# A graph network on one NeuronCore: the search for edges cut into chunks, and the second linear pass multiplied 64 weight columns at a time

### What does this kernel compute?

```python
def _gin_conv(x, src, dst, W_a, b_a, W_b, b_b):
    agg = jax.ops.segment_sum(x[src], dst, num_segments=N)
    h = agg + x
    h = jax.nn.relu(h @ W_a + b_a)
    return h @ W_b + b_b
...
h = jax.nn.relu(_gin_conv(x, src, dst, W1, b1, W2, b2))
out = _gin_conv(h, src, dst, W3, b3, W4, b4)
```

### What does the change do?

Five things in one.

1. The search runs in chunks of four columns (EARLY). Chunk 0 alone is searched and turned into codes before gin1. The seven setup columns and `group_i` move to `xc`. The comparisons L2183 are moved: eight ahead of the counting, six behind it.
2. The codes of chunks 1 to 3 are made inside gin1's loop: POOL's 8 gathers each ahead of halves 0, 4 and 8, the eight steps `code_step` on DVE in turns 1, 5 and 9, eight PE transposes and eight DVE copies (`turn_late`, `late_column`) in turns 2 and 3, 6 and 7, 10 and 11. The split of x (`split_step`) moves into turn 0.
3. gin2's product is `piece_product_by_columns`: for each block three products of 64 columns, two of one array half and one of the other, in turn left and right.
4. gin2 has 22 units instead of 21 and 32 gathered halves instead of 36. Its gathers are written out instead of looped.
5. The last half of each pass gathers 13 tiles instead of 16 (`skipped`): the last three hold only padding.

```diff
+EARLY = 4
-NEAR_HALVES = {"gin1": 24, "gin2": 36, "gcn1": 22, "gcn2": 22}
+NEAR_HALVES = {"gin1": 24, "gin2": 32, "gcn1": 22, "gcn2": 22}
-DENSE_NODES = {"gin1": 9800, "gin2": 8400, "gcn1": PAIRS * PN, "gcn2": PAIRS * PN}
+DENSE_NODES = {"gin1": 9800, "gin2": 8800, "gcn1": PAIRS * PN, "gcn2": PAIRS * PN}
+TILES = -(-E // P)
+LATE = {q: (4 * q - 3, 4 * q - 2) for q in (1, 2, 3)}
...
+def skipped(p, k, close):
+
+    return ET - TILES if close and k == near_halves(p) - 1 else 0
...
+            rows_of_tiles(0, EARLY)
+            hold(pool, "pool", edges_known, 1)
+            edges_of_chunk(0)
+            hold(pool, "pool", firsts_known, 2)
+            rows_of_tiles(EARLY, KCOLS)
...
-                    for t in range(G):
+                    last = skipped(p, k, close) if isinstance(k, int) else 0
+                    for t in range(G - last):
...
+                        for q in LATE:
+                            if k == LATE[q][0] - 1:
+                                hold(pool, "pool", late_turned_ps, 2 * EARLY * (q - 1))
+                                edges_of_chunk(q)
                         half(k, k % ring, k // ring, near_idx)
...
+                def turn_late(q, n, k):
+
+                    if n == 0:
+                        hold(pe, "pe", grid_made, q + 1)
+                    m = 2 * EARLY * (q - 1) + n
+                    pe.wait_ge(late_turned, m)
+                    pe.wait_ge(added.sem, added.done(p, SUB * (SUBS * k + n % 6 // 2) + SUB - 1))
+                    part = chunk_code if n < EARLY else next(iter(chunk_edges(q)))
+                    nc.tensor.transpose(ps[:, 6, P:2 * P], part[:, n % EARLY, :], ident[:, :]).then_inc(late_turned_ps, 1)
...
+            def piece_product_by_columns(c, r, landed, bank):
+
+                hold(pe, "pe", piece_in[r], landed * 16)
+                pe.sem_inc(asked_pe, 1)
+                left, right = (ps[at_:at_ + HID, bank, 0:UN].rearrange("p (g n) -> p g n", g=UNIT) for at_ in (0, HID))
+                for t in range(c * HIS, min((c + 1) * HIS, NT)):
+                    got = piece(r)[:, :, (t - c * HIS) * PN:(t - c * HIS + 1) * PN]
+                    even = t % 2 == 0
+                    if not even:
+                        nc.tensor.matmul(right, low[:, t, :], got, start=False, stop=False)
+                    nc.tensor.matmul(left, high_mid[:, t, 0:HID], got, start=(t == 0), stop=(t == NT - 1))
+                    last = nc.tensor.matmul(right, high_mid[:, t, HID:P], got, start=(t == 0), stop=(t == NT - 1))
+                    if even:
+                        last = nc.tensor.matmul(left, low[:, t, :], got, start=False, stop=False)
+                last.then_inc(piece_used.sem, 1)
...
+                        for q in LATE:
+                            if turn == LATE[q][0] and b % 8 == 4 and b < 64:
+                                code_step(q, b // 8)
+                        for q, n in late_here(turn, b, 2):
+                            late_column(q, n)
                         if k is None:
+                            if b % 6 == 5 and b // 6 < 5:
+                                split_step(b // 6)
                             continue
...
+            dve.wait_ge(pairs_in, 32)
+            for d in range(PAIR_RING - 1):
+                close_sources(d)
+            dve.wait_ge(consts, 7)
+            link(v.tensor_copy(ident_b[:, :], ident[:, :]))
+            link(v.tensor_copy(group_f[:, :], group_i[:, :]))
+            close_sources(PAIR_RING - 1)
+            dve.wait_ge(xload, 16 * 4)
+            count_tiles(0, EARLY)
+            last_tiles(0, EARLY)
+            count_tiles(EARLY, 10)
+            first_edges(0, EARLY)
+            count_tiles(10, KCOLS)
+            last_tiles(EARLY, KCOLS)
+            for d in range(PAIR_RING, DIST):
+                close_sources(d)
```

More of the change, by code:

```diff
@@ L211, in build @@
         dst_less = nodes[:, grid_at + KCOLS * P:grid_at + 2 * KCOLS * P].rearrange("p (c e) -> p c e", e=P)
[L212 to L218, removed]
+        x_left = nodes[:, ROWB // 4:ROWB // 4 + NT * C].rearrange("p (t c) -> p t c", c=C)
         code_at = ROWB // 2
@@ L296, in build @@
         src_lo = carve(KCOLS * P)
+        late_at = at[0]
+        carve(2 * EARLY * P)
         at[0] = 0
@@ L557, in subs_after, with late_places, late_here, late_before @@
             return [divmod(m, SUBS) for m in range(first, last)]
+        def late_places(q):
+            return [(LATE[q][1] + n // 6, n % 6 // 2, n % 2, n) for n in range(2 * EARLY)]
+        def late_here(turn, at_, each):
+            return [(q, n) for q in LATE for t, s, u, n in late_places(q)
+                    if t == turn and at_ == (10 * s + 7 + 2 * u if each == 1 else 20 * s + 23 + 4 * u)]
+        def late_before(turn, f):
+            return sum((t, 10 * s + 7) < (turn, f) for q in LATE for t, s, u, n in late_places(q))
         def dense_blocks(e):
@@ L838, in gathers @@
                     hold(pool, "pool", near_idx_in, 16)
+                    hold(pool, "pool", edges_known, 2)
                     for k in range(near_halves(p)):
+                        for q in LATE:
+                            if k == LATE[q][0] - 1:
+                                hold(pool, "pool", late_turned_ps, 2 * EARLY * (q - 1))
+                                edges_of_chunk(q)
                         half(k, k % ring, k // ring, near_idx)
                     return
-                if close and p != "gin2":
+                if close and p == "gin2":
+                    for k in range(near_halves(p)):
+                        half(k, k % ring, k // ring, None)
+                    return
+                if close:
                     hold(pool, "pool", all_src_in, 16)
@@ L1218, in _ @@
                 last.then_inc(pairs_used, 1)
-            answer(lambda: nc.tensor.transpose(ps[0:1, 7, 0:P], far[:, :], ident[:, :]))
-            pe.wait_ge(grid_made, 1)
-            for q in range(KCOLS // SUB):
-                for part, bank in ((grid_code, q), (grid_lo, 4 + q)):
-                    for c in range(SUB):
-                        last = nc.tensor.transpose(ps[:, bank, c * P:(c + 1) * P], part[:, q * SUB + c, :], ident[:, :])
-                    last.then_inc(grid_turned_ps, 1)
+            pe.wait_ge(grid_made, 1)
+            for part, bank in ((chunk_code, 4), (next(iter(chunk_edges(0))), 5)):
+                for c in range(EARLY):
+                    last = nc.tensor.transpose(ps[:, bank, c * P:(c + 1) * P], part[:, c, :], ident[:, :])
+                last.then_inc(grid_turned_ps, 1)
+            answer(lambda: nc.tensor.transpose(ps[0:1, 7, 0:P], far[:, :], ident[:, :]))
             def rest(close):
@@ L1450, in _ @@
                 act.sem_inc(counts_out[h], 16)
-            for q in range(KCOLS // SUB):
-                for part, bank, n in ((code, q, 2 * q + 1), (src_lo, 4 + q, 2 * q + 2)):
-                    act.wait_ge(grid_turned_ps, n)
-                    nc.scalar.activation(part[:, q * SUB * P:(q + 1) * SUB * P], ps[:, bank, :], ACT.Copy).then_inc(grid_turned, 1)
+            for part, bank, n in ((code, 4, 1), (src_lo, 5, 2)):
+                act.wait_ge(grid_turned_ps, n)
+                nc.scalar.activation(part[:, 0:EARLY * P], ps[:, bank, :], ACT.Copy).then_inc(grid_turned, 1)
             def rest(close):
@@ L1873, in split_rows @@
             def split_rows(p):
-                if p == "gin1":
-                    high, mid, lo = (parts1[:, :, q:q + C] for q in (0, C + 1, 2 * C + 1))
-                    left, src = x_left, xn[:, :, :]
-                    link(v.memset(parts1[:, :, C:C + 1], 1.0))
-                elif p == "gin2":
+                if p == "gin2":
                     dve.wait_ge(stored, 16 * PARTS)
@@ L2219, in _ @@
             link(v.scalar_tensor_tensor(far[:, :], crowd[:, :], float(N), far[:, :], ALU.mult, ALU.max))
+            for step in range(8):
+                code_step(0, step)
+            first_edges(EARLY, KCOLS)
             dve.wait_ge(pairs_used, DIST)
```

162 lines of the change are left out of this document (106 added, 56 removed).

### What did one profiled run look like?

One profiled execution on the slowest core, in us unless ns is written; L12 is line 12 of the kernel. 1 busy time (PEld: TensorE's weight loads), 2 busy tenths in 40 slices (PEclk: granted clock), 3 DMA queues, 4 the chain that ended last, 5 costly groups with the idle time before them and its releaser, 6 DMA issues.

```text
span 12016.5 us, 159456 instructions
## 1 busy us (share of the span) xinstructions
PE 7819.2 (65%) x44902; PEld 5671.3 (47%) x44902; DVE 6687.7 (56%) x18838; ACT 1841.9 (15%) x1636; POOL 8160.1 (68%) x8452
## 2 busy tenths in 40 slices
PE   5999899899776666667666665766666500321325
PEld 3775565667554555545555544545555400321324
DVE  8996111221566666666666666766666601553557
ACT  5997000000011111111111111111111000000000
POOL 5452774667577777767777776777777567777771
PEclk8998999999788887878778787888788755665667
DMA  3442554889400000010000001000000021222221
GB/s 93 144 144 101 156 160 114 260 255 290 110 13 13 13 13 13 13 16 13 13 13 13 13 13 16 13 13 13 13 13 13 10 41 33 62 49 44 62 50 38
DMA packets 655610, 746.87 MB, mean 62 GB/s; under 512 B 265849, under 2 KB 395675, under 8 KB 655109
## 3 DMA queue, kind: packets, MB, share of 16 engines
q10 hardware_dynamic: 199808, 395.94, 10.2%
q0 software_dynamic: 267776, 156.25, 8.8%
q1 hardware_dynamic: 187654, 190.17, 5.2%
HBM read 566.06 MB, written 175.70 MB: 62 GB/s over the span
## 4 chain that ended last, share of the span: by engine, by line
POOL 52%; PE 18%; issue 17%; DVE 3%; DMA 0%; ACT 0%; SPq 0%; DVEq 0%; POOLq 0%; ACTq 0%
POOL work L832 52%; PE ps L999 13%; PE ps L933 1%; PE ps L1068 1%; PE ps L1151 1%; PE ps L1031 0%; PE ps L1162 0%; PE ps L1179 0%; PE ps L1046 0%; PE ps L1127 0%; DVE nodes L1643 0%; PE ps L1185 0%; PE ps L1177 0%; SPq L637 0%; DVE work L1563 0%
## 5 line engine op out<-in xcount | busy, mean ns | idle before, releaser
L832 POOL DMA_INDIRECT work<-tab_sp,nodes x4992 | 4726.7, 947 | 1724.3 <-issue 1520.6
L1046 PE MATMUL ps<-work 128*128 128x192 f32 x9984 | 2669.1, 411 | 1908.8 <-DVE work L1711 1869.8
L1046 PEld LDWEIGHTS ps<-work 128*128 128x128 f32 x9984 | 1990.8, 232 | 2484.8 <-issue 1464.0
L1938 DVE TENSOR_TENSOR work<-work,ps 128x192 f32 x4992 | 1744.2, 349 | 710.2 <-PE ps L1046 359.2
L832 POOL DMA_INDIRECT work<-tab_att,nodes x1664 | 1604.2, 964 | 627.0 <-issue 627.0
L1031 PE MATMUL ps<-work,wk 128*32 128x144 f32 x10080 | 1757.8, 327 | 2.3 <-DVE work L1938 2.3
L1711 DVE TENSOR_TENSOR work<-work,ps 128x512 f32<-128x512 f32 x1248 | 855.0, 685 | 1342.8 <-DMA work<-tab_sp,nodes 1312.4
L1363 ACT ACTIVATE work<-zero 128x2496 f32<-128x2496 f32 x318 | 725.4, 2282 | 5450.6 <-PE ps L1031 5445.2
L1031 PEld LDWEIGHTS ps<-work,wk 128*32 128x32 f32 x10080 | 1146.0, 124 | 556.8 <-issue 363.3
L1926 DVE TENSOR_TENSOR work<-work,ps 128x384 f32<-128x384 f32 x2496 | 1363.7, 547 | 0.0
L999 PE MATMUL ps<-nodes,work 128*96 128x400 fp8e4 (+1 forms) x6958 | 1249.4, 335 | 62.5 <-DVEq L1889 62.5
(11 more groups left out here) (276 smaller groups left out, 6299.5 us busy)
## 6 DMA issues: line engine op xcount, KB each, us to landing
nodes<-counts_d ACTq DMA_DIRECT2D x639, 550.0 KB, 4.7
counts_d<-nodes SPq DMA_DIRECT2D x50, 2475.0 KB, 8.4
work<-tab_sp,nodes POOLq DMA_INDIRECT x4992, 2.4
work<-edge_rows SPq DMA_DIRECT2D x112, 320.0 KB
edge_rows<-work ACTq DMA_DIRECT2D x104, 320.0 KB, 2.2
work<-tab_att,nodes POOLq DMA_INDIRECT x1664
work<-tab_gcn,nodes POOLq DMA_INDIRECT x704
work<-tab_h,idx POOLq DMA_INDIRECT x576
```

The source lines that it names most:

```text
L832: pool.indirect_dma_start(out=rows(p, r)[:, t, 0:ROW[p]], out_offset=None, in_=TABLE[p], in_offset=bass.IndirectOffsetOnAxis(ap=place, axi ...
L1046: last = nc.tensor.matmul(moment_place(t), u0[:, s % 2, t % SUB, :], vb[:, t % AHEAD, :, :].rearrange("p k j -> p (k j)"), start=True, sto ...
L1938: v.tensor_tensor(to, to, got, ALU.add).then_inc(mom_added.sem, 1)
```

### How fast was the old version?

| | |
|---|---|
| median of 3 runs | 12021.71 us (12021.7 to 12029.88) |
| the profiled execution: time, span | 12018.31 us, 12016.5 us |
| PE, DVE, ACT, POOL busy (share of the span) | 65%, 56%, 15%, 68% |
| search: start of the span to the first one-hot row of gin1 | 0 to 157.4 us |
| gin1, loop that builds the counts | 157.4 to about 1090 us |
| gin2, products | 1241.2 to 2041.5 us |
| gcn1 and gcn2, products | about 2147 to 3111 us |
| sp1, sp2, sp3 | about 3170 to 9554 us |

### What did the forecast say?

It took ACT to set gin1's loop with DVE nearly full, PE alone gin2, POOL's gathers the spline passes. gin2 151, front 32 and gathers 15 sum to 198 off 12021.7: 11824 us, range 11795 to 11890.

### What happened to the run time?

Run time went down by 1.5%.

The changed kernel takes 11835.92 us (median of four runs, 11835.72 to 11845.08), the kernel before 12021.7: a ratio of 0.9847, 95% interval 0.9834 to 0.9861, 186 us less. The forecast was 11824, in a range of 11795 to 11890. The profiled execution is the longest of the four, 11845.08 with a span of 11843.2; a later one of the same kernel (last experiment) has a span of 11834.1. Two executions of the experiments ran slow, at a lower mean clock (product by columns alone, 14120.92 us at 0.648; runs of eight, 12899.18 at 0.629); without them the medians of these two are 11952.08 and 11838.87.

A forecast was written before the change was run, and what follows sets the result against it.

The forecast's parts named there:

- The likeliest case: Whole kernel: everything goes as forecast, 11824 us, with a span given as 11795 to 11860; chance 80%.
- gin2, 151 less: gin2: left and right matmuls overlap at 0.173 us a pair, POOL's 509 gathers become the later; 151 us less.
- The search, 54 less: Search before gin1: with one chunk searched, first one-hot rows come at 103 us, so the loop starts 54 us earlier.
- The loop gives back 22: gin1's loop: split of x, code steps and late copies moved into it cost 22 us, bounds 12 and 45.
- 1 a chunk: gin1's loop: the late copies and transposes, with waits between PE and DVE, cost 1 us a chunk, 3 in all.
- each copy costs a step of ACT: gin1's loop: the assumption for the late copies behind the upper bound of 45 us; a step is 0.93 us.
- The sign that I named: gin1's loop: if the forecast is right, ACT has idle time only in turns 0, 1, 5 and 9.
- the third rival: gin1's loop gives back what the search saves: 24 exchanges at 2.3 us cost ACT 55, about 11872 us; chance 5%.
- The skipped gathers, 15: Three spline passes and the attention's collection: three gathers fewer save 3.75 us in each, 15 us together.
- the last gather decides a pass's end: Spline passes and collection: the chain is POOL-bound to its last gather, so three fewer at 1.25 us save 3.75.
- The sum: Whole kernel: 151 for gin2, 32 for the front and 15 for skipped gathers make 198 us less, 11824 us.
- The rivals with a partial overlap and with none: gin2: halves overlap only in part, 0.21 us a pair, 11908 us (7%); or run one after another, 12348 us (8%).

The follow-up runs named there:

- last experiment: The changed kernel itself, unchanged, measured again beside the same kernel with the padded gathers put back: 11838.7 us, ratio 0.9846.
- product by columns alone: The kernel before with only gin2's product by column halves (21 units, 36 gathered halves, old search): 11953.81 us, ratio 0.9944.
- runs of eight: The changed kernel with gin2's 64-column matmuls in runs of eight left ones, then eight right ones: 11839.11 us, ratio 0.985.
- The runs in another order: The changed kernel with gin2's matmuls all left first in each piece: 12086.61 us; in runs of four: 11839.19; in runs of eight: 11839.11.
- those with 21 and 23 units: 21: kernel before with gin2's product by column halves alone, 11953.81 us; 23: changed kernel with 23 units and 28 gathered halves, 11808.23 us.

### Why was the prediction right?

The likeliest case came about. By its steps:

- *gin2, 151 less:* 147.6 to 148.8 by the traces. A pair costs 0.170 us (0.173 taken). POOL decides, PE waits 32.7 us (30 forecast), the last near sums start at 1865.8 where about 1858 was said, and 6 of these 8 us are the front, which came out later. The runs in another order show the overlap to be the cause, and those with 21 and 23 units show the bound. The Trainium skill ("TensorE: Matmul & The Clock Gate", Part 3) is right that column groups run at the same time; by my estimate from its 2.38 times for three of them a pair would have cost 0.22 us, and here two cost 0.170. Its rule that loads overlap only across row groups does not fit this trace: 64-column loads of one row group took 111 ns on the mean, and yet the matmuls, one load for each, followed each other every 0.085 us.
- *The search, 54 less:* 57, first one-hot row at 100.41 (103 forecast). The comparisons did run beside POOL's memset (2.95 to 13.61), seven in 12.70 us from 8.39 on, and POOL's first twelve gathers came at 1.25 us instead of 1.8, which I had as a bound (the next twelve at 1.25 to 1.8).
- *The loop gives back 22:* 30.5, and here the sizes were off in three places. The split cost 10.8 instead of 7.7: I had let 3 us of slack in turn 0 take up a part, and moving the split out showed that it takes up none. The code steps cost 9.6 instead of 11.7. The 24 late copies cost 10.1 instead of 3, 0.4 us each: "1 a chunk" (0.125 each) was a choice without a row behind it, and the truth lies between it and the bound "each copy costs a step of ACT" (0.93). The sign that I named, ACT idle in turns 0, 1, 5 and 9 only, was wrong too: turns 2, 3, 6, 7, 10, 11 have gaps under the copies. That was my sign for the third rival, and its mechanism is there: PE waited 8.9 us in 12 waits for DVE's late copies. Only its size, 0.4 us an exchange instead of 2.3, keeps it small.
- *The skipped gathers, 15:* 8 to 12. The spline passes gave 0.3 to 2.4 us each (before against after) or 0.5 to 2.0 (with and without the gathers) instead of 3.75. The failing step is that the last gather decides a pass's end: with three gathers fewer PE's last two quarters do, the first two tiles of them at half the clock.
- *The sum:* 12 us too much was forecast (198 against 186). The loop took 8 more than said, the gathers gave 3 to 7 less, gin2 3 less, the search 3 more: 11 to 15 in all. Two sums around it were wrong. The likeliest case's own terms add up to 11805 to 11862, not from 11795 on. And with the 19.4 us of the split and the code steps the late copies take the front's whole gain from (54 - 19.4) / 24 = 1.4 us an exchange on, not from 2.3; at 2.3 the time would be 11876, not 11872.

The rivals with a partial overlap and with none are excluded by the starts 0.02 us apart and the 0.170 us a pair, the third by the 30 us that the loop took more.

### What carries over to other kernels?

When weights fill half of TensorE's columns, a product can be cut by column halves, and each half's matmuls need not alternate strictly; but price the next engine before counting the gain, since here POOL took over after 148 of the 196 us that PE needed less (800 against 3234 x 0.170 + 54 = 604), and sharing the work anew gave 28 more. In a loop whose three engines are full, work that is moved in is paid whole in lumps (3 us at once are hidden by no slack over the turn), while pieces of half a microsecond, spread out, are hidden for the most part (6.1 of 9.6 us here). A pass ends with its slowest tail: before cutting transfers at its end, look at what their consumer still has to do.

### What was not expected of the hardware?

- Matmuls to the other column half pass waiting ones: with 16 or 17 in a run each change of side still saved (33 x 0.170 - 4.31) / 2 = 0.65 us, nearly four matmuls.
- The pace of POOL's gathers differs between runs of one kernel by 0.1% (2078.14 and 2076.50 us for 1660), enough for 9 us in 11840.
- POOL's gathers take longer beside DVE's long steps. At 111.05 and 121.63 one took 4.39 and 4.38 us, beside DVE's subtractions of 128x3136 (111.21, 3.42 us, and 121.78, 3.41), against 0.95 otherwise; beside a cast of that size (116.92, 1.78 us) 3.08. It cost nothing that shows: with the split ahead of the loop the loop ended at the same time.
